# Two products start on kept sums that ScalarE writes into PSUM, and two quarter sums of x come from accumulating transfers

## The chip, the cores and the metric

The kernel runs on one core of one Trainium2 chip. The metric is the device time of one execution in microseconds (us). The profile names the core's engines PE (TensorE's matmuls), PEld (its weight loads), DVE (VectorE), ACT (ScalarE), POOL (GpSimd) and SP (SyncE, which here issues transfers and waits). "Idle before" an instruction is the time for which its engine had nothing to do just ahead of it.

## The reference

```python
def reference(x, itok_B_3_7, L0_cond_weight, L1_cond_A, L1_cond_B):
    # x (8, 512, 2048), weight (8, 2048, 2048), A (8, 2048, 16), B (8, 16, 2048), ids (8,)
    w = L0_cond_weight[ids]
    x = x + jnp.einsum('bsi,boi->bso', x, w)
    Bx = jnp.einsum('bni,bri->bnr', x, L1_cond_B[ids])
    x = x + jnp.einsum('bnr,bor->bno', Bx, L1_cond_A[ids])      # SCALING is 1
    return x
```

So for each of eight batches there is one product of 512 tokens by 2048 by 2048 with a weight that the batch's id picks, a residual, and a correction of rank 16.

## The kernel before

**Seven products in place of eight.** A batch's x and weight are cut into quadrants, and the batch is computed by a scheme of the Strassen-Winograd kind: seven products P1 to P7 of sums of quadrants. The output rows are walked in eight tiles j of 128 features. One product of one j is a *unit*, so a batch has 56 units. Units 0 to 31 are group 1 (P1, P5, P6, P4 for each j), units 32 to 55 are group 2 (P2, P7, P3 for each j). The residual is folded in by adding an identity block to the weights.

**A unit.** Each factor is split into a high and a low part of a short float type, and a unit is 24 matmuls of 128x128 by 256 tokens: 16 of `w_hi` against `form_hi` and `form_lo` (L784), then 8 of `w_lo` against `form_hi` (L790). It collects in one of four PSUM banks, `tb[u % 4]`. A unit's 512 KB of weights come by one transfer from SP, seven units ahead. VectorE forms the sum of two weight tiles or adds the identity (`w_raw<-w_raw`, 3 or 4 units ahead), ScalarE writes the high part (`w_hi<-w_raw`, L325, two units ahead), VectorE the low part (`w_lo<-w_raw,w_hi`, one unit ahead).

**Forms of x.** The left factors are seven forms of x, split into `form_hi[0..6]` and `form_lo[0..6]`, each in two pieces of 128x1024. Quarters of x are loaded into `x_raw`: A11 and A12 live in `x_first`, A21 and A22 in a part of `kept`. For the forms of P7 and P3, VectorE computes s3 = A21 + A11 and u = A22 + A12, each 128x1024 and in place, and s4 = s3 - u. ScalarE splits s3 at step 4 (8 in the first batch) for piece 0 and at step 19 for piece 1.

**Sums that are kept.** From the units of group 1, q11, q21 and q12 are made and kept in SBUF (`kept`). In group 2 VectorE adds a finished bank to them: the output tile `y[j % 2]` gets q11 + P2, q12 - P7, q21 - P7 and q12 - P3 (L505 and L508). `y` is then stored by SP, multiplied by B on PE (`bx`, four matmuls after steps 38, 41, ...), and reused two j later, once the store has landed (`stored`). In the next batch the correction is made on PE (`ta`), copied to `y` by ScalarE and added to the output by an accumulating transfer that POOL issues (`add_out`, L488; `added` tells of its landing). So `y[0]` and `y[1]` go to j = 0 and 1 of group 2 only when the last corrections of the batch before have landed.

**Order.** Every engine runs its own list, written out by step u in its `row` function, and waits for semaphores in that order. A late entry holds up all behind it on that engine. In step u ScalarE's list has last `split_w(b, u + 2)`, which waits until PE is through with the high part of unit u. The four banks turn with u, so unit u needs the bank of unit u - 4 read out.

## Time and profile before

| | us |
|---|---|
| median of 3 runs | 1443.03 |
| lowest, highest | 1434.88, 1443.92 |
| the profiled execution's own time | 1443.03 |
| its span from first to last instruction | 1441.3 |

The profiled execution is the median one, and 1.7 us of it lie outside the span. Busy times of the engines overlap, so they do not add up to the span.

### The profile page before, as it was taken

The page shows a single profiled execution, that of the slowest core. Times are in us where ns is not written, and L with a number is a line of the kernel's source. Part 1 is how long each engine was busy: PE and PEld are TensorE (multiplying, and loading weights), DVE is VectorE, ACT ScalarE, POOL GpSimd, SP SyncE. Part 2 cuts the span into 40 slices and gives each one's busy share as a digit, 9 for nine tenths or more (in the row PEclk, how much of TensorE's full clock was granted, in tenths as well). Part 3 has the DMA queues.
Part 4 walks back from the last instruction along what each step waited for, and adds up shares of the span by engine and source line. Part 5 has one row for each costly group of instructions (what it writes and reads, how often), then busy time and mean ns, then how long its engine had stood idle before and what let it go on. Part 6 is the DMA issues. An engine that isn't in the chain of part 4 may idle for free.

```text
span 1441.3 us, 28891 instructions
## 1 busy us (share of the span) xinstructions
PE 1396.8 (97%) x11136; PEld 1371.4 (95%) x11136; DVE 1346.4 (93%) x1749; ACT 758.2 (53%) x880; POOL 55.6 (4%) x67
## 2 busy tenths in 40 slices
PE   4999999999999999999999999999999999999995
PEld 4999999999999999999999999999999999999994
DVE  6899999999999999998999999999999999999785
ACT  4345555555555555555555555555555565555452
POOL 0000000000000000000000000000000000000001
PEclk8999999999999999999999999999999999999997
DMA  6777878988799987998879988799878998788833
GB/s 235 242 226 239 270 254 261 280 268 286 236 284 266 286 268 225 293 268 286 266 220 297 264 283 260 232 279 277 277 253 248 282 278 268 252 261 251 255 117 117
DMA packets 111400, 367.84 MB, mean 255 GB/s; under 512 B 11936, under 2 KB 25248, under 8 KB 111264
## 3 DMA queue, kind: packets, MB, share of 16 engines
q1 hardware_dynamic: 103200, 336.64, 69.2%
q0 software_dynamic: 8064, 29.36, 12.5%
q8 instruction: 89, 1.46, 0.4%
q14 instruction: 47, 0.39, 0.1%
HBM read 303.04 MB, written 62.91 MB: 254 GB/s over the span
## 4 chain that ended last, share of the span: by engine, by line
PE 84%; DVE 7%; issue 2%; DMA 2%; POOL 0%; ACT 0%; SPq 0%; POOLq 0%; DVEq 0%; ACTq 0%
PE tb L784 52%; PE tb L790 27%; PE bx L737 3%; DVE w_lo L508 2%; DVE w_raw L505 2%; DMA outT<-y 2%; PE ta L750 2%; DVE form_lo L508 1%; DVE y_lo L508 1%; DVE kept L505 1%; DVE y L508 0%; POOL kept L500 0%; DVE b_parts L508 0%; SPq L207 0%; DVE t_parts L508 0%
## 5 line engine op out<-in xcount | busy, mean ns | idle before, releaser
L784 PE MATMUL tb<-form_hi,w_hi 128*128 128x256 f32 x3584 | 882.5, 284 | 17.8 <-ACT w_hi L325 13.8
L784 PE MATMUL tb<-form_lo,w_hi 128*128 128x256 f32 x3584 | 881.8, 284 | 0.0
L325 ACT ACTIVATE w_hi<-w_raw 128x1024 fp32r<-128x1024 f32 x448 | 474.4, 1059 | 574.0 <-PE tb L784 454.5
L784 PEld LDWEIGHTS tb<-form_hi,w_hi 128*128 128x128 f32 x3584 | 689.5, 192 | 23.4 <-ACT w_hi L325 10.5
L784 PEld LDWEIGHTS tb<-form_lo,w_hi 128*128 128x128 f32 x3584 | 689.8, 192 | 5.5
L508 DVE TENSOR_TENSOR w_lo<-w_raw,w_hi 128x1024 fp32r<-128x1024 f32 x448 | 548.8, 1225 | 8.6 <-ACT w_hi L325 7.3
L790 PE MATMUL tb<-form_hi,w_lo 128*128 128x256 f32 x3584 | 509.1, 285 | 11.2 <-DVE w_lo L508 10.6
L790 PEld LDWEIGHTS tb<-form_hi,w_lo 128*128 128x128 f32 x3584 | 462.8, 192 | 17.5 <-DVE w_lo L508 15.9
L505 DVE TENSOR_TENSOR w_raw<-w_raw 128x1024 f32<-128x1024 f32 x256 | 313.5, 1224 | 0.0
L488 POOL DMA_DIRECT2D outT<-y x56 | 48.6, 869 | 1298.1 <-ACT y L325 1298.1
L325 ACT ACTIVATE y_hi<-y 128x1024 fp32r<-128x1024 f32 x56 | 59.3, 1058 | 43.4 <-PE bx L737 43.4
L508 DVE TENSOR_TENSOR form_lo<-kept,form_hi 128x1024 fp32r<-128x1024 f32 x62 | 76.0, 1226 | 0.2
L508 DVE TENSOR_TENSOR y_lo<-y,y_hi 128x1024 fp32r<-128x1024 f32 x56 | 68.8, 1228 | 0.0
L325 ACT ACTIVATE y<-ta 128x1024 f32<-128x1024 f32 x56 | 57.5, 1026 | 20.5 <-PE ta L750 20.5
L325 ACT ACTIVATE form_hi<-kept 128x1024 fp32r<-128x1024 f32 x62 | 65.0, 1048 | 1.8 <-DVE kept L508 1.7
L508 DVE TENSOR_TENSOR form_lo<-x_first,form_hi 128x1024 fp32r<-128x1024 f32 x48 | 58.7, 1225 | 5.6 <-ACT form_hi L325 5.6
L325 ACT ACTIVATE form_hi<-x_first 128x1024 fp32r<-128x1024 f32 x50 | 52.3, 1046 | 12.7 <-DMA x_first<-xT 9.1
L505 DVE TENSOR_TENSOR w_raw<-w_raw,eye 128x128 f32<-128x128 f32 x192 | 55.5, 289 | 3.5 <-DMA w_raw<-wT 3.5
L505 DVE TENSOR_TENSOR y<-tb,kept 128x256 f32<-128x256 f32 x56 | 23.9, 426 | 33.8 <-DMA outT<-y 33.8
L737 PE MATMUL bx<-y_hi,b_parts 128*128 128x512 f32 x128 | 50.3, 393 | 3.0 <-DVE y_lo L508 3.0
L737 PE MATMUL bx<-y_lo,b_parts 128*128 128x512 f32 x128 | 50.7, 396 | 0.0
L508 DVE TENSOR_TENSOR y<-kept,tb 128x256 f32<-128x256 f32 x112 | 47.3, 423 | 0.7 <-PE tb L790 0.6
(44 smaller groups left out, 496.8 us busy)
## 6 DMA issues: line engine op xcount, KB each, us to landing
w_raw<-wT SPq DMA_DIRECT2D x448, 512.0 KB, 5.0
kept<-xT SPq DMA_DIRECT2D x62, 512.0 KB, 5.8
outT<-y SPq DMA_DIRECT2D x56, 512.0 KB, 6.8
outT<-y POOLq DMA_DIRECT2D x56, 512.0 KB, 7.7
x_first<-xT SPq DMA_DIRECT2D x48, 512.0 KB, 6.2
a_raw<-aT SPq DMA_DIRECT2D x56, 128.0 KB, 5.7
outT<-kept SPq DMA_DIRECT2D x8, 512.0 KB, 4.9
y<-xT SPq DMA_DIRECT2D x2, 512.0 KB, 8.1
```

The costliest lines, as they stand in the source:

```text
L325: return nc.scalar.activation(out, in_, COPY)
L488: nc.gpsimd.dma_start(out_pair(b, j), y[j % 2][:, :], accum_op=ADD).then_inc(added[j % 2], 16)
L505: return nc.vector.tensor_tensor(out, a, b, ADD)
L508: return nc.vector.tensor_tensor(out, a, b, SUB)
L737: last = nc.tensor.matmul(bx[:, :], b_parts[:, h * P:(h + 1) * P], part_[:, h * TOKENS:(h + 1) * TOKENS], start=j == 0 and h == 0 and n == ...
L750: last = nc.tensor.matmul(ta[:, h * TOKENS:(h + 1) * TOKENS], a_parts[:, h * P:(h + 1) * P], t_parts[:, :], start=True, stop=True)
L784: last = nc.tensor.matmul(out, w_hi[u % 2][:, k * P:(k + 1) * P], x[:, k * HALF_TOK:(k + 1) * HALF_TOK], start=k == 0 and n == 0, stop=False)
L790: last = nc.tensor.matmul(out, w_lo[u % 2][:, k * P:(k + 1) * P], form_hi[f][:, k * HALF_TOK:(k + 1) * HALF_TOK], start=False, stop=k == K ...
```

## The change

Four things are changed.

1. **Seeds.** For P2 and P3 of each j, ScalarE copies the kept sum (q11 or q12, 128x256) from SBUF into the bank ahead of the unit (`seed`), and the unit's first matmul no longer clears the bank, so that the product is added to what stands there. `seed(b, u + 1)` stands in step u. It waits until the bank's last user (unit u - 3) has been read out, and PE waits for it (`seeded`).
2. **Reading out.** The bank of P2 or P3 then holds the output itself. ScalarE copies it to `y` (`evict_seeded`), in place of VectorE's addition or subtraction. With it the wait for `stored` or `added` of that `y` goes from VectorE's list to ScalarE's for P2.
3. **Sums of x.** s3 and u come from accumulating transfers that POOL issues (`add_x`): A21 += A11 and A22 += A12, straight from x in DRAM. VectorE's two additions for each piece and SP's loads of A11 for them are gone, and s4 is formed with the other sign, so that P3 is added.
4. **POOL's list** has `add_x` of piece 0 ahead of the batch's `add_out`, and that of piece 1 between the third and the fourth.

The semaphores `evicted` and `x_op_done` are counted anew.

```diff
                         load_w(u + AHEAD, this if u + AHEAD < UNITS else after)
                     if u == 3 and first:
                         sp.wait_ge(x_op_done, 12)
-                        for quad in (A11, A21, A12, A22):
+                        for quad in (A21, A22, A12):
                             load_x(b, quad, 0)
                     if u == 3 and prev:
                         store(b - 1, OT - 1)
...
                         if b * OT - OT + j >= 2:
                             sp.wait_ge(a_ready, b * OT - OT + j - 1)
                         load_a(before, j)
-                    if u == 6:
-                        sp.wait_ge(x_op_done, x_op(b, "s3", 0))
-                        load_x(b, A11, 1)
                     if u == 10:
-                        sp.wait_ge(x_op_done, x_op(b, "a22_a12", 0))
+                        sp.wait_ge(x_op_done, x_op(b, "lo2", 0))
                         load_x(b, A12, 1)
                     if u == 14:
                         sp.wait_ge(x_op_done, x_op(b, "s4", 0))
...
                         load_x(b, A22, 1)
                     if more:
                         if u == 18:
-                            sp.wait_ge(x_op_done, x_op(b, "s3", 1))
+                            sp.wait_ge(x_op_done, x_op(b, "lo2", 0))
                             load_x(b + 1, A11, 0)
                         if u == 26:
                             sp.wait_ge(x_op_done, x_op(b, "s4", 1))
...
                             load_x(b + 1, A21, 0)
                         if u == 51:
                             sp.wait_ge(x_op_done, x_op(b, "lo6", 1))
-                            load_x(b + 1, A11, 0)
                             load_x(b + 1, A22, 0)
                         if u == 50:
                             load_a(this, 0)
...
                 act.wait_ge(unit_done, b * UNITS + u + 3)
                 copy(q11[:, at(j)], tb[u % 4][:, 0:HALF_TOK]).then_inc(p1_copied, 1)
+            def seed(b, u):
+
+                j, kind = unit(u)
+                j4, kind4 = unit(u - 4)
+                if kind4 == "P1":
+                    act.wait_ge(p1_copied, b * OT + j4 + 1)
+                elif kind4 in ("P2", "P3"):
+                    act.wait_ge(seed_evicted, b * SEEDS + seeds(u - 4))
+                else:
+                    act.wait_ge(evicted, b * EVICTS + evicts(u - 4))
+                copy(tb[u % 4][:, 0:HALF_TOK], (q11 if kind == "P2" else q12)[:, at(j)]).then_inc(seeded, 1)
+
+            def evict_seeded(b, u):
+
+                j, kind = unit(u)
+                act.wait_ge(unit_done, b * UNITS + u + 3)
+                if kind == "P2" and b < LAST and j >= 2:
+                    act.wait_ge(stored[j % 2], 16 * (b * 4 + j // 2))
+                elif kind == "P2" and 0 < b < LAST:
+                    act.wait_ge(added[j % 2], 16 * (b * 4))
+                elif kind == "P3" and b == LAST:
+                    act.wait_ge(evicted, b * EVICTS + 24 + 2 * j + 2)
+                n = 0 if kind == "P2" else 2
+                copy(y_of(b, j)[:, n, :], tb[u % 4][:, 0:HALF_TOK]).then_inc(seed_evicted, 1)
+
             def split_form(f, piece, raw):
                 copy(form_hi[f][:, part(piece)], raw[:, :]).then_inc(x_hi_ready, 1)
...
             def split_y(b, j):
-                act.wait_ge(evicted, b * UNITS + 24 + 4 * j + 4)
+                act.wait_ge(evicted, b * EVICTS + 24 + 2 * j + 2)
+                act.wait_ge(seed_evicted, b * SEEDS + 2 * j + 2)
                 if not isinstance(b, int) or b * OT + j > 0:
                     act.wait_ge(bx_done, b * OT + j)
                 copy(in_four(y_hi), y_of(b, j)).then_inc(y_hi_ready, 1)
...
                 for u in range(UNITS):
                     if u > 0 and unit(u - 1)[1] == "P1":
                         copy_p1(b, u - 1)
+                    if u > 0 and unit(u - 1)[1] in ("P2", "P3"):
+                        evict_seeded(b, u - 1)
+                    if prev and u == 0:
+                        evict_seeded(b - 1, UNITS - 1)
+                    if u + 1 < UNITS and unit(u + 1)[1] in ("P2", "P3"):
+                        seed(b, u + 1)
                     if prev and u == 1:
                         split_y(b - 1, OT - 1)
                         split_b(b - 1, OT - 1)
...
                         split_form(1, piece, x_raw[A12])
                     if u == (8 if first else 4) or u == 19:
                         piece = int(u == 19)
-                        act.wait_ge(x_op_done, x_op(b, "s3", piece))
+                        act.wait_ge(s3_added, 16 * (b * 2 + piece + 1))
                         form_free(b, -2)
                         split_form(6, piece, x_raw[A21])
                     if u == (14 if first else 12) or u == 27:
...
             pool.wait_ge(ones_ready, 1)
             nc.gpsimd.affine_select(eye[:, :], eye[:, :], [[-1, P]], mybir.AluOpType.is_equal, 0.0,
                                     base=0, channel_multiplier=1).then_inc(eye_ready, 1)
-            for b in range(BATCH - 1):
-                for j in range(OT):
-                    add_out(b, j)
+            def add_x(b, piece):
+
+                for quad, other, done in ((A21, A11, s3_added), (A22, A12, u_added)):
+                    pool.wait_ge(x_loaded[quad], 16 * (b * 4 + 1 + piece))
+                    nc.gpsimd.dma_start(x_raw[quad][:, :], xT[bass.ds(b, 1), other, piece, :, :]
+                                        .rearrange("b p n -> p (b n)"), accum_op=ADD).then_inc(done, 16)
+
+            for b in range(BATCH):
+                add_x(b, 0)
+                for j in range(3 if b > 0 else 0):
+                    add_out(b - 1, j)
+                add_x(b, 1)
+                for j in range(3, OT if b > 0 else 3):
+                    add_out(b - 1, j)
             for n, tile in enumerate(range(TAIL_TURN - 1, 2 * OT, TAIL_TURN)):
                 pool.wait_ge(tail_scalar, n + 1)
                 nc.gpsimd.tensor_tensor(tail_y(tile), in_four(tail_sb(n)), tail_y(tile), ADD).then_inc(tail_pool, 1)
...
                     sub(nu[:, :], bank(u), q11[:, at(j)]).then_inc(evicted, 1)
                 if kind == "P4":
                     add(q21[:, at(j)], bank(u), nu[:, :]).then_inc(evicted, 1)
-                if kind == "P2":
+                if kind == "P7":
                     y_home(b, prev, j)
-                    add(c_tile(b, j, 0), bank(u), q11[:, at(j)]).then_inc(evicted, 1)
-                if kind == "P7":
                     sub(c_tile(b, j, 3), bank(u), q12[:, at(j)]).then_inc(evicted, 1)
                     sub(c_tile(b, j, 1), q21[:, at(j)], bank(u)).then_inc(evicted, 1)
-                if kind == "P3":
-                    sub(c_tile(b, j, 2), q12[:, at(j)], bank(u)).then_inc(evicted, 1)
             def evict_p5(b, u):
                 j, kind = unit(u)
-                dve.wait_ge(evicted, b * UNITS + 3 * j + 1)
+                dve.wait_ge(evicted, b * EVICTS + 3 * j + 1)
                 sub(q12[:, at(j)], nu[:, :], bank(u)).then_inc(evicted, 1)
             def split_form(f, piece, raw):
...
                 first = not prev
                 for u in range(UNITS):
                     if u > 0:
-                        if unit(u - 1)[1] in ("P6", "P4", "P2", "P7", "P3"):
+                        if unit(u - 1)[1] in ("P6", "P4", "P7"):
                             evict(b, u - 1, prev)
-                    elif prev:
-                        evict(b - 1, UNITS - 1, prev)
                     if prev and u == 2:
                         split_b(b - 1, OT - 1)
                         split_y(b - 1, OT - 1)
...
                         split_a(b - 1, A_LO[u])
                     if u == (5 if first else 1) or u == 17:
                         piece = int(u == 17)
-                        for quad in (A11, A21):
-                            dve.wait_ge(x_loaded[quad], 16 * (b * 4 + 1 + piece))
-                        add(x_raw[A21][:, :], x_raw[A21][:, :], x_raw[A11][:, :]).then_inc(x_op_done, 1)
                         dve.wait_ge(x_hi_ready, x_hi_op(b, "hi2", piece))
                         split_form(1, piece, x_raw[A12])
                     if u == (9 if first else 5) or u == 21:
                         piece = int(u == 21)
                         dve.wait_ge(x_hi_ready, x_hi_op(b, "hi7", piece))
                         split_form(6, piece, x_raw[A21])
-                        dve.wait_ge(x_loaded[A22], 16 * (b * 4 + 1 + piece))
-                        add(x_raw[A22][:, :], x_raw[A22][:, :], x_raw[A12][:, :]).then_inc(x_op_done, 1)
                     if u == (13 if first else 9) or u == 25:
                         piece = int(u == 25)
-                        dve.wait_ge(x_op_done, x_op(b, "a22_a12", piece))
-                        sub(x_raw[A22][:, :], x_raw[A21][:, :], x_raw[A22][:, :]).then_inc(x_op_done, 1)
+                        dve.wait_ge(s3_added, 16 * (b * 2 + piece + 1))
+                        dve.wait_ge(u_added, 16 * (b * 2 + piece + 1))
+                        sub(x_raw[A22][:, :], x_raw[A22][:, :], x_raw[A21][:, :]).then_inc(x_op_done, 1)
                     if u == (15 if first else 13) or u == 29:
                         piece = int(u == 29)
                         dve.wait_ge(x_hi_ready, x_hi_op(b, "hi3", piece))
...
             def bank_free(b, u):
-                if not isinstance(b, int) or b * UNITS + u >= 4:
-                    if unit(u - 4)[1] == "P1":
+                if unit(u)[1] in ("P2", "P3"):
+                    pe.wait_ge(seeded, b * SEEDS + seeds(u))
+                elif b * UNITS + u >= 4:
+                    if unit(u - 4)[1] in ("P2", "P3"):
+                        pe.wait_ge(seed_evicted, (b * SEEDS if u >= 4 else b * SEEDS - SEEDS) + seeds(u - 4))
+                    elif unit(u - 4)[1] == "P1":
                         pe.wait_ge(p1_copied, b * OT + unit(u - 4)[0] + 1)
                     else:
-                        pe.wait_ge(evicted, (b * UNITS if u >= 4 else b * UNITS - UNITS) + evicts(u - 4))
+                        pe.wait_ge(evicted, (b * EVICTS if u >= 4 else b * EVICTS - EVICTS) + evicts(u - 4))
             def product(b, u):
                 kind = unit(u)[1]
...
                     for n, x in enumerate((form_hi[f], form_lo[f])):
                         last = nc.tensor.matmul(out, w_hi[u % 2][:, k * P:(k + 1) * P],
                                                 x[:, k * HALF_TOK:(k + 1) * HALF_TOK],
-                                                start=k == 0 and n == 0, stop=False)
+                                                start=k == 0 and n == 0 and kind not in ("P2", "P3"), stop=False,
+                                                skip_group_check=True)
                 last.then_inc(hi_used, 1)
                 pe.wait_ge(w_lo_ready, b * UNITS + u + 1)
                 for k in range(KT):
                     last = nc.tensor.matmul(out, w_lo[u % 2][:, k * P:(k + 1) * P],
                                             form_hi[f][:, k * HALF_TOK:(k + 1) * HALF_TOK],
-                                            start=False, stop=k == KT - 1)
+                                            start=False, stop=k == KT - 1, skip_group_check=True)
                 last.then_inc(unit_done, 1)
             def row(b, prev, more):
```

On ScalarE, in group 2 around the end of P2 of j = 3 (steps 41 to 43). `y_hi` and `b_parts` are the split of a finished output tile and of B, `tb<-kept` is a seed, `y<-tb` the reading out. Before:

```order
L325 ACTIVATE w_hi<-w_raw 128x1024 [waits w_formed,w_lo_ready,hi_used] x2
L325 ACTIVATE y_hi<-y 128x1024 [waits bx_done,evicted]
L325 ACTIVATE b_parts<-b_raw 128x8x16
L325 ACTIVATE form_hi<-x_first 128x1024 [waits unit_done,x_loaded0]
L325 ACTIVATE w_hi<-w_raw 128x1024 [waits w_loaded2,w_lo_ready,hi_used]
```

And now:

```order
L333 ACTIVATE y<-tb 128x256 [waits stored1,unit_done]
L333 ACTIVATE tb<-kept 128x256 [waits evicted]
L333 ACTIVATE y_hi<-y 128x1024 [waits bx_done,seed_evicted,evicted]
L333 ACTIVATE b_parts<-b_raw 128x8x16
L333 ACTIVATE form_hi<-x_first 128x1024 [waits unit_done,x_loaded0]
L333 ACTIVATE w_hi<-w_raw 128x1024 [waits w_loaded2,w_lo_ready,hi_used]
L333 ACTIVATE tb<-kept 128x256 [waits seed_evicted]
```

The wait for the landing of a store now stands ahead of the seed of P3, the splits of the step and the high part of the weights of unit 44.

On POOL, from the first batch on; `x_loaded2` and `x_loaded3` tell of A21 and A22. Before:

```order
L493 AFFINE_SELECT eye<-eye 128x128 [waits ones_ready]
L488 DMA outT<-y 128x1024 [waits stored0,ta_copied]
L488 DMA outT<-y 128x1024 [waits stored1,ta_copied]
```

And now, from the second batch's turn on:

```order
L540 DMA kept<-xT 128x1024 [waits x_loaded2]
L540 DMA kept<-xT 128x1024 [waits x_loaded3]
L529 DMA outT<-y 128x1024 [waits stored0,ta_copied]
L529 DMA outT<-y 128x1024 [waits stored1,ta_copied]
L529 DMA outT<-y 128x1024 [waits stored0,ta_copied]
L540 DMA kept<-xT 128x1024 [waits x_loaded2]
L540 DMA kept<-xT 128x1024 [waits x_loaded3]
L529 DMA outT<-y 128x1024 [waits stored1,ta_copied]
```

Four accumulating transfers have been added to the eight of a batch, and the two of piece 1 come between the third and the fourth.

On VectorE, at the start of group 2. Before:

```order
L508 TENSOR_TENSOR kept<-kept 128x1024 [waits x_loaded3,x_loaded2]
L505 TENSOR_TENSOR y<-tb,kept 128x256 [waits added0,unit_done]
L505 TENSOR_TENSOR w_raw<-w_raw,eye 128x128 [waits w_loaded2]
L508 TENSOR_TENSOR w_lo<-w_raw,w_hi 128x1024 [waits unit_done,w_hi_ready]
L505 TENSOR_TENSOR w_raw<-w_raw 128x1024 [waits w_formed,w_loaded1]
L508 TENSOR_TENSOR y<-tb,kept 128x256 [waits unit_done]
L508 TENSOR_TENSOR y<-kept,tb 128x256
```

And now:

```order
L560 TENSOR_TENSOR kept<-kept 128x1024 [waits x_loaded3,x_loaded2]
L557 TENSOR_TENSOR w_raw<-w_raw,eye 128x128 [waits w_loaded2]
L560 TENSOR_TENSOR w_lo<-w_raw,w_hi 128x1024 [waits unit_done,w_hi_ready]
L557 TENSOR_TENSOR w_raw<-w_raw 128x1024 [waits w_formed,w_loaded1]
L560 TENSOR_TENSOR y<-tb,kept 128x256 [waits added0,unit_done]
L560 TENSOR_TENSOR y<-kept,tb 128x256
```

The addition after P2 is gone, and the wait for `added0` stands at P7, a unit later.

## Rows read from the trace of the kernel before

**Rows 1.** The page: its span and the engines' busy time, share and instructions

```profile
span 1441.3 us, 28891 instructions
PE 1396.8 (97%) x11136; PEld 1371.4 (95%) x11136; DVE 1346.4 (93%) x1749; ACT 758.2 (53%) x880; POOL 55.6 (4%) x67
```

**Rows 2.** Who PE waited for from 60 to 1415: us in total, times, longest

```profile
PE tb L790 <- DVE w_lo L508: 4.8, 12, 0.6
```

**Rows 3.** Seven stretches of 174 us from 60 to 1278: busy time of each engine, summed

```profile
sum 1218.00, PE 1212.55 PEld 1192.37 DVE 1171.31 ACT 658.61 POOL 42.56; mean PE 173.22 PEld 170.34 DVE 167.33 ACT 94.09 POOL 6.08
```

**Rows 4.** Timeline of PE at one of its holes: start us, length us, line, what

```profile
570.68 0.28 PE L784 MATMUL tb<-form_hi,w_hi 128*128 128x256 f32 x1
570.80 0.28 PE L784 MATMUL tb<-form_lo,w_hi 128*128 128x256 f32 x1
571.69 1.21 PE L790 MATMUL tb<-form_hi,w_lo 128*128 128x256 f32 x8 [0.61 <-DVE w_lo L508]
```

**Rows 5.** Groups by line and shape: out<-in, count, busy us, mean ns, idle before

```profile
L505 DVE TENSOR_TENSOR y<-tb,kept 128x256 f32<-128x256 f32 x56 | 23.9, 426 | 33.8 <-DMA outT<-y 33.8
L508 DVE TENSOR_TENSOR y<-kept,tb 128x256 f32<-128x256 f32 x112 | 47.3, 423 | 0.7 <-PE tb L790 0.6
L505 DVE TENSOR_TENSOR kept<-kept,x_first 128x1024 f32<-128x1024 f32 x32 | 39.1, 1222 | 0.0
L325 ACT ACTIVATE kept<-tb 128x256 f32<-128x256 f32 x64 | 23.9, 373 | 0.0
L325 ACT ACTIVATE a_parts<-a_raw 128x256 fp32r<-128x256 f32 x56 | 22.7, 406 | 0.0
```

**Rows 6.** Who VectorE waited for over the span: us in total, times, longest

```profile
DVE y L505 <- DMA outT<-y: 33.8, 20, 3.1
```

**Rows 7.** The page's DMA queues: packets, MB, share of 16 engines' span

```profile
q1 hardware_dynamic: 103200, 336.64, 69.2%
q0 software_dynamic: 8064, 29.36, 12.5%
```

**Rows 8.** Stretches of the fourth batch: length, busy by engine, PEclk, DMA share, GB/s

```profile
584.00:656.00 72.00, 72.00 (x592) 71.47 (x591) 68.89 (x88) 39.92 (x47) 5.55 (x7) 1.00 0.94 279
596.00:608.00 12.00, 12.00 (x100) 11.91 (x100) 11.94 (x16) 6.72 (x9) 0.77 (x2) 1.00 0.99 311
704.00:716.00 12.00, 11.93 (x92) 11.37 (x92) 11.37 (x17) 5.54 (x7) 0.00 (x0) 1.00 0.90 305
```

**Rows 9.** Timeline of VectorE, fourth batch: the addition after P2 of j = 0, 3

```profile
650.30 0.42 DVE L505 TENSOR_TENSOR y<-tb,kept 128x256 f32<-128x256 f32 x1 [1.62 <-DMA outT<-y]
...
678.30 0.42 DVE L505 TENSOR_TENSOR y<-tb,kept 128x256 f32<-128x256 f32 x1 [2.48 <-DMA outT<-y]
```

**Rows 10.** Timeline of PE: first matmul of units 34, 43 and 44

```profile
650.85 0.28 PE L784 MATMUL tb<-form_hi,w_hi 128*128 128x256 f32 x1
...
679.25 0.28 PE L784 MATMUL tb<-form_hi,w_hi 128*128 128x256 f32 x1
...
682.13 0.28 PE L784 MATMUL tb<-form_hi,w_hi 128*128 128x256 f32 x1
```

**Rows 11.** Timeline of ScalarE in step 42 of the fourth batch

```profile
676.64 1.06 ACT L325 ACTIVATE y_hi<-y 128x1024 fp32r<-128x1024 f32 x1 [1.01 <-PE bx L737]
677.61 0.29 ACT L325 ACTIVATE b_parts<-b_raw 128x128 fp32r<-128x128 f32 x1
677.81 1.04 ACT L325 ACTIVATE form_hi<-x_first 128x1024 fp32r<-128x1024 f32 x1
678.76 1.04 ACT L325 ACTIVATE w_hi<-w_raw 128x1024 fp32r<-128x1024 f32 x1
```

**Rows 12.** Fourth batch's third `add_out`; us to landing of it, A21 (issued 592.0), weights (596.7)

```profile
595.44 0.86 POOL L488 DMA_DIRECT2D outT<-y  x1 [11.11 <-ACT y L325]
outT<-y POOLq DMA_DIRECT2D x1, 512.0 KB, 8.7
...
kept<-xT SPq DMA_DIRECT2D x1, 512.0 KB, 4.8
...
w_raw<-wT SPq DMA_DIRECT2D x1, 512.0 KB, 7.7
```

**Rows 13.** ScalarE at step 19, PE at the start of unit 21

```profile
607.32 1.05 ACT L325 ACTIVATE form_hi<-kept 128x1024 fp32r<-128x1024 f32 x1
608.26 1.05 ACT L325 ACTIVATE w_hi<-w_raw 128x1024 fp32r<-128x1024 f32 x1
...
611.63 0.28 PE L784 MATMUL tb<-form_hi,w_hi 128*128 128x256 f32 x1
```

**Rows 14.** ScalarE in the first batch, waiting for A12; PE's waits up to 60

```profile
45.28 1.06 ACT L325 ACTIVATE form_hi<-x_first 128x1024 fp32r<-128x1024 f32 x1 [6.73 <-DMA x_first<-xT]
...
PE tb L784 <- ACT w_hi L325: 13.8, 2, 10.5
```

24 lines of the change are left out of this document (16 added, 8 removed).

## The prediction, made before the changed kernel was run

> **What bounds the kernel now.** I read the page's first part first. PE is busy for 1396.8 of 1441.3 us and VectorE for 1346.4, ScalarE for 758.2 [rows 1]. Two engines look full, so the next question is which of them is late for the other. From 60 to 1415 us PE waits 12 times for `w_lo` of VectorE, 4.8 us in all and never longer than 0.6 [rows 2]. So PE sets the pace, and VectorE with its 93% is nearly always just in time. A busy PE can still hide holes, since a matmul's row lasts 0.28 us and the next begins 0.12 us later [rows 4]: the hole there lasts from 570.80 to 571.69, 0.89 in place of 0.12, so 0.77 are lost where the row says 0.61. Over seven batch-long stretches PE is idle for 1218.00 - 1212.55 = 5.45 us [rows 3]. The timeline has some 22 holes there, counting those that no semaphore is named for, and with 0.16 hidden in each, 3.5 us come on top. **All that steady work can give back is about 9 us**, 0.6% of the time. The rest outside is the start and the tail.
>
> The third resource is the transfers. In the fourth batch the 16 DMA engines are busy for 0.94 of the 72 us from 584 to 656 and for 0.99 from 596 to 608 [rows 8], though VectorE's list shows no wait there for weights.
>
> **What leaves VectorE.** P2's addition, 64 in the kernel, 426 ns; P3's subtraction, 64, 423 ns (the row of 112 holds those of P7 too); s3 and u, 32 of 1222 ns [rows 5]. That is 27.3 + 27.1 + 39.1 = 93.5 us, and VectorE falls to 1253, or 87%. On the path this is worth only what PE waits for VectorE: the 9 us above. I take all of them, since each hole comes after a pile of 1.2 us pieces on VectorE of which one goes; if the holes stay, the gain is 0. What is late next, once VectorE is not, is ScalarE's list and the landings.
>
> **What ScalarE takes on.** 128 readings out of a bank at 373 ns (the nearest row copies the same shape from PSUM to SBUF), 47.7 us. A write into PSUM is not in the trace; its bounds are 373 ns and the 406 ns of a copy of that width within SBUF [rows 5], 47.7 to 52 us for 128. The sum is about 98 us and ScalarE comes to 856, 59%: hidden, as long as the order within the list holds nothing up. For the seeds' price the Trainium skill (ScalarE: Activation LUTs, Step-by-step: what each stage is for) says that ScalarE reaches PSUM faster than SBUF. By it a seed would be no dearer than the smaller of the two bounds; no row of this case shows such a write.
>
> **The order within ScalarE's list** is where I expect the gain to be paid back. A seed stands one unit ahead of its use, 2.88 us. But the seed of P3 stands behind the reading out of P2, and that now waits for the old `y` to be stored or added to. VectorE waited 20 times for this, 33.8 us in all, up to 3.1 [rows 6]. PE did not notice, as a late addition delays nobody at once. Three places per batch have it: j = 0, 3 and 7.
> - j = 0, fourth batch: the landing lets VectorE go at 650.30 [rows 9]. From there 0.27 (start to start) to the seed, 0.36 for it and 0.06 for the semaphore is 650.99, and PE wanted its bank at 650.85 [rows 10]. That costs 0.15 us. I take 0.2, with 0.1 for the seed of unit 38, which waits behind the splits of step 36.
> - j = 3: the landing lets go at 678.30 [rows 9]; the seed of unit 43 is there at 679.0, in time for 679.25 [rows 10]. Behind it stand `y_hi` 0.97, `b_parts` 0.20, `form_hi` 0.95 and `w_hi` 0.95 from start to start [rows 11], and then the seed of unit 44: 678.30 + 0.54 + 3.07 + 0.42 = 682.3 against 682.13. That costs 0.2.
> - j = 7 has the same shape with a store issued at about 708, where transfers are busy for 0.90 [rows 8]. A load of A11 ahead of it goes and an accumulation beside it comes; I take 0.3.
>
> With six batches for the first place and seven for the others, 6 x 0.3 + 7 x 0.2 + 7 x 0.3 = **5.3 us**. Bounds are 0, if stores land 0.5 us earlier than now, and 20 landings x 2 = 40 us, if they land 2 us later.
>
> **What the transfers take on.** An accumulation costs the engines 12.5% of 1441.3 us over 56 = 3.2 us each, a plain transfer of the same 512 KB 69.2% of 1441.3 over 336.64 MB, times 0.52, = 1.55 us [rows 7]. The nearest row adds into DRAM, not into SBUF; adding into SBUF may be cheaper, down to the plain 1.55. Per batch four accumulations come and two plain loads go: 12.9 - 3.1 = 9.8 us of engine time. A batch lasts 174 us, so the mean share rises by 0.056. The two of piece 1 fall into the stretch with 0.94. Its 67.7 busy us of 72 become 74.1, 2.1 more than there are; at the plain price they would be 70.8 and fit. Weights ordered at 596.7 landed after 7.7 us [rows 12]. They are ordered seven units ahead and wanted three or four units ahead, so they have some 3.5 units of 2.88 us, 10 us. I let this excess go unpaid in the forecast and keep it as a rival.
>
> Here a rule speaks against the change: the Trainium skill (DMA: Bandwidth & Descriptors, SWDGE vs HWDGE vs iDMA) has each DMA engine take turns between the software queue and the hardware ones. The third `add_out` took 8.7 us [rows 12], where its share of engine time is 3.2, and by that rule weights would wait in turn as long as the software queue has work; that is the third rival below, and no term of this sum.
>
> **Waiting for s3.** ScalarE now waits for an accumulation in step 19. A21, issued at 592.0, is there at 596.8 in the fourth batch; its accumulation queues behind `add_out`, issued at 595.44 and landed 8.7 us later, at 604.2 [rows 12], and lands 2.6 to 5 us after that, at 606.8 to 609.2. The split of s3 ran at 607.32 and the `w_hi` behind it ended at 609.3, for a unit that began at 611.63 [rows 13]. So 2.3 us of slack stand against up to 1.9 of delay. I take 0.4 per batch (0 to 1.5) for seven batches, **2.8 us**. In the first batch A21 is now loaded first, but A12 stays third in the queue, and ScalarE's wait until 45.28 [rows 14] stays; an accumulation beside it may add up to 1.5, I take 0.5. POOL's `add_out` from the fourth on are issued up to 4 us later, and their next user is 20 us away. At the tail ScalarE's copy takes the place of VectorE's, 0.05 us shorter, and the split behind it has no engine to cross: -0.2.
>
> **Sum.** Of the profiled execution, 1443.03: -9 + 5.3 + 2.8 + 0.5 - 0.2 = -0.6, so **1442 us**. The profiled execution is the median of the runs, so nothing is converted.
>
> **Rivals.**
> 1. *The whole 9 us come* and no seed is late: landings come no later and the stores are issued earlier, as VectorE is. For it: 0.5 us less would do, and over the span transfers take 82% of the engines [rows 7]. Against it: at two places the forecast's chains end 0.15 us and more behind PE [rows 9, 10]. 1443 - 9 = 1434. Chance 0.25.
> 2. *ScalarE stands behind landings*: y's store or addition lands 2 us later than now at the three places of seven batches. It decides from about 0.3 us of delay on. Each of the 20 waits then costs its 2 us on PE, since nothing between P2's end and P3's start gives way: 1442 + 40 - 5 = 1477. For it: 0.94 of the engines are taken where j = 0 waits [rows 8]. Against it: the software queue's own additions have no neighbour at that time. Chance 0.07; half of that delay, 1457 to 1460, 0.05.
> 3. *Transfers become the bound*: the excess of 2.1 us in each of seven batches reaches PE through late weights, 15 us, and 1442 + 15 = 1457. It needs the full 3.2 us for an accumulation into SBUF, and weights more than 3 us later than now. Chance 0.08.
> 4. *The start closes too*: PE's second wait for ScalarE in the first batch, 13.8 - 10.5 = 3.3 us, goes. Against it: ScalarE's row names A12's landing, and A12 is still third in the queue [rows 14]. 1434 - 3 = 1431. Chance 0.04.
>
> My forecast has the remaining 0.51. A time within 1% of 1443, which is 1428.6 to 1457.5, is about what a measurement of this kernel can't tell from no change. Faster by more takes the fourth rival and 2 us of luck: 0.03. Slower by more takes the second or the third at their upper halves: 0.15. Within 1%: 0.82. The range goes from the first rival's 1434, less 1, to the third's 1457.
>
> **What would show it.** In the changed trace VectorE should be busy for 1253 us and ScalarE for 856. PE's waits for `w_lo` should be gone but for the start; new ones should name ScalarE (`tb`, the seeds) at units 34, 44 and 55 and `w_hi` near unit 21, 0.1 to 0.5 us each. The software queue's share should rise from 12.5% to about 19.6%; less than 16.5% would mean that accumulating into SBUF is nearly as cheap as a plain load. Weights landing over 11 us after their issue, with VectorE waiting for them, would be rival 3. Holes of PE of over 1 us at the three places would be rival 2. The prediction is wrong if PE's work itself changes, as by a lower clock or a slower first matmul on a seeded bank, which no row of before can show.

## The result, and the profile after

| | changed kernel | kernel before, in the same runs |
|---|---|---|
| median | 1429.62 us | 1441.45 us |
| lowest, highest | 1428.88, 1430.42 (4 runs) | 1434.88, 1443.92 (4 runs) |
| span of the profiled execution | 1428.7 us | 1441.3 us |

The ratio is 0.9929, with a 95% interval from 0.9903 to 0.9955. Between the medians the changed kernel is faster by 11.8 us; the ratio puts it at 0.7%, with an interval that reaches from 6.5 to 14 us. (In the later groups of runs the kernel before had medians of 1439.5 to 1440.5, so 10 to 11 us is as good a figure.) The forecast was 1442 with a range from 1433 to 1457, so the time lies below the range. The nearest of the rivals in number are the fourth (1431) and the first (1434).

The page's first part answers to [rows 1], the sum over the seven stretches to [rows 3], and the queues to [rows 7]:

```profile
span 1428.7 us, 29122 instructions
PE 1388.4 (97%) x11136; PEld 1367.4 (96%) x11136; DVE 1282.1 (90%) x1589; ACT 830.1 (58%) x1136; POOL 84.3 (6%) x99
```

```profile
sum 1218.00, PE 1216.91 PEld 1201.18 DVE 1127.43 ACT 727.91 POOL 68.41; mean PE 173.84 PEld 171.60 DVE 161.06 ACT 103.99 POOL 9.77
```

```profile
q1 hardware_dynamic: 100896, 328.25, 67.2%
q0 software_dynamic: 12672, 46.14, 18.0%
```

PE's idle time in those 1218 us fell from 5.45 to 1.09. VectorE has 160 pieces fewer, as counted ahead (64 + 64 + 32), and ScalarE 256 more. Who PE still waits for between 60 and 1405 us (us in total, times, longest; before it was [rows 2]) is one line, and it is a new one, the seeds:

```profile
PE tb L829 <- ACT tb L333: 0.9, 4, 0.3
```

**Where the time came from.** The start of each unit's first matmul gives each batch's length. Before, the first batch took 188.5 us and batches 1 to 7 together 1218.5. Now they take 186.1 and 1208.3. The piece behind the last batch is 23.9 us in both. So 10.2 us come from steady work, 2.4 from the start, nothing from the tail. The two profiled executions are 12.6 us apart, the medians 11.8.

(Numbered batches count from 0, so batches 1 to 7 are the steady work, and the fourth batch is batch 3.) For the steady part I took, for each of the 56 units, the shortest time it has in any of batches 1 to 7 of either kernel, and called stretched what a unit takes beyond that. Over these batches this is 13.3 us before and 3.1 after. Before, it sat mostly in unit 7 (4.8 us), in unit 3 (1.6) and in units 38 to 53 of group 2 (5.6, of which 0.8 in unit 38). Units 3 and 7 now have none and units 39 to 53 only 0.2; what is left is at units 36 to 38 (2.8), nearly all of it new.

**The new wait.** ScalarE and PE in the fourth batch at units 34 to 38 (start us, length us, engine, line, what, idle before it and who ended it):

```profile
643.87 0.39 ACT L333 ACTIVATE y<-tb 128x256 f32<-128x256 f32 x1 [1.50 <-DMA outT<-y]
644.15 0.38 ACT L333 ACTIVATE tb<-kept 128x256 f32<-128x256 f32 x1
644.46 1.02 ACT L333 ACTIVATE y<-ta 128x1024 f32<-128x1024 f32 x1
...
653.81 0.39 ACT L333 ACTIVATE y<-tb 128x256 f32<-128x256 f32 x1 [2.35 <-DMA outT<-y]
654.09 0.38 ACT L333 ACTIVATE tb<-kept 128x256 f32<-128x256 f32 x1
...
656.49 1.04 ACT L333 ACTIVATE w_hi<-w_raw 128x1024 fp32r<-128x1024 f32 x1
657.44 0.37 ACT L333 ACTIVATE tb<-kept 128x256 f32<-128x256 f32 x1
```

```profile
654.52 0.39 PE L829 MATMUL tb<-form_hi,w_hi 128*128 128x256 f32 x1 [0.33 <-ACT tb L333]
...
657.86 0.39 PE L829 MATMUL tb<-form_hi,w_hi 128*128 128x256 f32 x1 [0.21 <-ACT tb L333]
```

At j = 0 ScalarE stands 1.50 us for a landing. Behind that wait stands its copy `y<-ta`, the last correction of the batch before, which feeds POOL's last `add_out`. It starts at 644.46 instead of as soon as `ta` is done, so that addition is issued later and lands at 653.7, and j = 1 waits 2.35 us for it. The seed for unit 37 then stands ready at 654.47 and PE had idled 0.33 us. One unit later it is the same again, 0.21, behind the chain of splits; this second one, the seed of unit 38, was in the forecast's list at 0.1 us per batch. So the forecast's mechanism exists, and the larger part of it was not where I had placed it.

### The profile page after: what moved, and what is told of

The parts are those of the page before. It is cut to its first block, busy times and chain, and to the rows that moved or that the text cites. A ratio compares the mean times of both kernels' runs of the same rounds, so it can differ in the third digit from the quotient of the medians.

```text
span 1428.7 us, 29122 instructions
## 1 busy us (share of the span) xinstructions
PE 1388.4 (97%) x11136; PEld 1367.4 (96%) x11136; DVE 1282.1 (90%) x1589; ACT 830.1 (58%) x1136; POOL 84.3 (6%) x99
## 4 chain that ended last, share of the span: by engine, by line
PE 76%; issue 12%; DMA 4%; ACT 2%; POOL 2%; DVE 1%; POOLq 0%; ACTq 0%; DVEq 0%
PE tb L829 47%; PE tb L836 24%; PE bx L778 4%; DMA outT<-y 4%; PE ta L791 1%; POOL outT L529 1%; ACT y L333 1%; POOL kept L540 0%; ACT w_hi L333 0%; ACT form_hi L333 0%; POOL kept L552 0%; DVE w_lo L560 0%; ACT tb L333 0%; ACT y_hi L333 0%; DVE form_lo L560 0%
## 5 line engine op out<-in xcount | busy, mean ns | idle before, releaser
L836 PE MATMUL tb<-form_hi,w_lo 128*128 128x256 f32 x3584 | 504.0, 283 | 5.5 <-DVE w_lo L560 5.5
L333 ACT ACTIVATE y<-tb 128x256 f32<-128x256 f32 (+1 forms) x116 | 44.9, 387 | 40.7 <-DMA outT<-y 35.4
L540 POOL DMA_DIRECT2D kept<-xT x32 | 30.7, 958 | 609.6 <-DMA kept<-xT 609.6
L557 DVE TENSOR_TENSOR w_raw<-w_raw,eye 128x128 f32<-128x128 f32 x192 | 54.6, 285 | 10.7 <-DMA w_raw<-wT 10.6
```

The lines of the kernel that those rows point to most:

```text
L333: return nc.scalar.activation(out, in_, COPY)
L540: nc.gpsimd.dma_start(x_raw[quad][:, :], xT[bass.ds(b, 1), other, piece, :, :] .rearrange("b p n -> p (b n)"), accum_op=ADD).then_inc(done ...
L557: return nc.vector.tensor_tensor(out, a, b, ADD)
L836: last = nc.tensor.matmul(out, w_lo[u % 2][:, k * P:(k + 1) * P], form_hi[f][:, k * HALF_TOK:(k + 1) * HALF_TOK], start=False, stop=k == K ...
```

## The experiments

The kernel before was timed again with each group of experiments. It had medians of 1439.64 us beside four kernels (seeds alone, accumulating transfers alone, VectorE loaded, the changed kernel with A12 first), 1440.53 beside four more (P2 or P3 alone, the two with late stores) and 1439.45 beside the rest, with 17 to 28 runs each. Each ratio is against the runs of its own group; a difference taken across groups carries about 1 us of doubt. The letters in the expectations are those of the theories as each text states them.

**Seeds without the accumulating transfers** (`evict_seeded` and `seed` stay; s3 and u are VectorE's again):

```diff
-                        act.wait_ge(s3_added, 16 * (b * 2 + piece + 1))
+                        act.wait_ge(x_op_done, x_op(b, "s3", piece))
...
+                        add(x_raw[A21][:, :], x_raw[A21][:, :], x_raw[A11][:, :]).then_inc(x_op_done, 1)
...
+                        add(x_raw[A22][:, :], x_raw[A22][:, :], x_raw[A12][:, :]).then_inc(x_op_done, 1)
```

> Seeds and ScalarE's reading out as in the changed kernel; s3 and u are formed by VectorE from loaded quarters as before. Theory A (what is gained in the batches is VectorE's lateness at single places, and each part of the change clears its own places): PE's holes of group 2 go, the hole of 0.8 us at step 6 of each batch stays, since it stands behind one of the additions of x; 6 us of the 12 are gained, 1435 to 1437, VectorE busy for 1292. Theory B (VectorE's load counts as a sum, and any relief of it is enough): 1431 to 1432. Theory C (the gain is the order of x's loads at the start): no gain in the batches, 1439 to 1441.

Measured: 1429.90, ratio 0.9933 [0.9917, 0.995]. That is the whole gain, level with the changed kernel. PE's idle time in the seven stretches is 0.48:

```profile
sum 1218.00, PE 1217.52 PEld 1201.75 DVE 1151.56 ACT 727.26 POOL 43.42; mean PE 173.93 PEld 171.68 DVE 164.51 ACT 103.89 POOL 6.20
```

The stretch of unit 7 went as well, though s3's sum is still VectorE's and stands just ahead of it. So it isn't so that each part of the change closes the holes of its own place.

**The accumulating transfers without the seeds:**

```diff
-                        if unit(u - 1)[1] in ("P6", "P4", "P7"):
+                        if unit(u - 1)[1] in ("P6", "P4", "P2", "P7", "P3"):
...
-                if unit(u)[1] in ("P2", "P3"):
-                    pe.wait_ge(seeded, b * SEEDS + seeds(u))
```

> s3 and u by accumulating transfers as in the changed kernel; VectorE adds the kept sums to P2 and P3 as before. Theory A: the holes at step 6 go, those of group 2 (0.2 to 0.6 us) stay: 1434 to 1437. Theory B: 1431 to 1433. Theory C (the start): 1439, all of it before 60 us. If the transfers' extra load costs anything it shows here without the seeds: over 1441.

Measured: 1435.48, ratio 0.9964 [0.9952, 0.9977]. Alone this part brings 4.2 us of the 1439.64. In its profiled execution, the slowest of its twelve (1440.31), units 3 and 7 are no longer stretched; those of group 2 are as before, but for unit 44, which has 4.5 us over the seven batches where it had 1.7. The two parts bring 9.7 and 4.2 us apart, 13.9 in sum, and 11.8 together in another group of runs. The intervals are too wide to say from this that they overlap; the kernels with A12 first, below, say it better.

**The changed kernel with VectorE loaded again.** The same number of pieces of 128x256 was put back, with no use for their result: one after each P2 and P3, three in a chain for each sum of x.

```diff
+                        if unit(u - 1)[1] in ("P2", "P3"):
+                            dve.wait_ge(unit_done, b * UNITS + u + 2)
+                            idle_work()
...
+                        for _ in range(3):
+                            idle_work()
```

> The changed kernel with idle work put back on VectorE where the removed additions stood: one addition of 128x256 from SBUF after each P2 and P3, and three in a row in place of each 128x1024 sum. Its results are not used. Theory A or B (VectorE's time is what was gained): PE's holes come back and the time goes to 1440 to 1443, VectorE busy for 1375. Rival (the gain is SP's or the transfers' order, or that VectorE no longer waits for landings): the time stays within 2 us of 1430.

Measured: 1435.91, ratio 0.9972 [0.996, 0.9985]. It is 6.0 us above the seeds alone in the same runs and 6.3 above the changed kernel, over half of the gain. VectorE's time matters, but 3.7 us of the gain stay, where I had expected none to, although its sum is back at that of before, 1346.4 us:

```profile
PE 1394.2 (97%) x11136; PEld 1370.1 (95%) x11136; DVE 1349.8 (94%) x1812; ACT 830.2 (58%) x1136; POOL 84.2 (6%) x99
```

**Only P2 seeded, and only P3 seeded** (sums of x on VectorE in both). With P3 alone the wait for `y`'s landing stays on VectorE; two places of its edit against the changed kernel:

```diff
-                    if u + 1 < UNITS and unit(u + 1)[1] in ("P2", "P3"):
+                    if u + 1 < UNITS and unit(u + 1)[1] in ("P3",):
...
+                if kind == "P2":
+                    add(c_tile(b, j, 0), bank(u), q11[:, at(j)]).then_inc(evicted, 1)
```

> Seed and reading out by ScalarE for P2 alone; P3 and the sums of x as before on VectorE. VectorE loses 27 us of work and also the wait for landings, 34 us. Theory D (what counts is that VectorE no longer stands behind landings): nearly all of the gain, 1430 to 1432. Theory B (its load as a sum): half of it, 1434 to 1436.

> Seed and reading out by ScalarE for P3 alone; P2 and its wait for the landing stay on VectorE. VectorE loses 27 us of work and keeps the wait. Theory D: little is gained, 1437 to 1440, and PE's holes at steps 7, 44 and 53 stay. Theory B: as much as with P2 alone, 1434 to 1436.

Measured: 1430.83, ratio 0.9936 [0.9918, 0.9954], and 1430.47, ratio 0.9935 [0.9913, 0.9957]. Each half of the seeds brings the whole gain of both. So the gain is not in proportion to the work taken from VectorE (B), and it does not hang on the landing wait's leaving VectorE (D): with P3 alone VectorE still has that wait. For P3 alone both theories had forecast less than was gained. VectorE's share with P3 alone is 93%, that of before:

```profile
PE 1388.9 (97%) x11136; PEld 1369.0 (96%) x11136; DVE 1326.7 (93%) x1685; ACT 794.6 (56%) x1008; POOL 55.6 (4%) x67
```

**P3 seeded, and VectorE's time in group 2 put back:** one idle piece of 128x256 after each P3.

```diff
+                        if unit(u - 1)[1] == "P3":
+                            dve.wait_ge(unit_done, b * UNITS + u + 2)
+                            idle_work()
```

> P3 alone seeded and read out by ScalarE, and an idle addition of 128x256 on VectorE after each P3, where its subtraction stood; its result is not used. VectorE's work in group 2 is again that of before, the seeds stay. Theory F (VectorE's lead over PE, lost at a landing, must be won back within group 2, and 0.34 us less per three units wins it): the holes at steps 44, 53 and 7 come back, 1436 to 1440. Rival (the seeds, the bank read out sooner, are what helps): 1430 to 1432.

Measured: 1439.62, ratio 1.0009 [0.9992, 1.0025]. All of the gain is gone. The seeds as such, a bank that starts filled and P3's reading out on ScalarE, bring nothing; the 0.33 us per tile of VectorE's time do. (The idle pieces also wait for P3's end, as the subtraction did; only 5 of the 63 had to, 2.1 us in all.) The profiled execution is the fastest of its twelve, 1435.60, and has 8.4 us of stretched units where P3 seeded without idle pieces has 1.4 and the kernel before 13.3.

**The same pieces, placed in group 1** (steps 24 to 31):

```diff
+                    if 24 <= u < 32:
+                        idle_work()
```

> P3 alone seeded and read out by ScalarE, and the same idle additions, eight per batch, on VectorE in steps 24 to 31 of group 1, where the traces show it 1.5 to 3.5 us ahead of PE. Their results are not used. Theory F: the same load at a place with lead costs nothing, 1430 to 1432. Theory B (VectorE's load as a sum): the same as with the idle work after P3.

Measured: 1434.29, ratio 0.9966 [0.9953, 0.9978]. VectorE is as busy as in the run before this one, 1346.1 against 1346.2 us:

```profile
PE 1390.8 (97%) x11136; PEld 1368.4 (96%) x11136; DVE 1346.1 (94%) x1749; ACT 794.1 (55%) x1008; POOL 55.5 (4%) x67
```

```profile
PE 1393.6 (97%) x11136; PEld 1369.8 (96%) x11136; DVE 1346.2 (94%) x1748; ACT 794.7 (55%) x1008; POOL 55.7 (4%) x67
```

In one group of runs, the same work in group 2 is 5.3 us dearer than in group 1. Against P3 seeded alone, which was timed in the group before, it costs 9.2 us in group 2 and 3.8 in group 1. I had expected next to nothing for group 1, and that was wrong: the pieces there take from the lead with which VectorE enters group 2, 3.3 us at step 30 without them and 1.2 with them. The landing wait of j = 0 then uses it up, and unit 38 is stretched by 2.9 us over the seven batches. The stretch of unit 7 stays away.

**Stores one step later, with the seeds and without:**

```diff
-Y_STORE = {36 + 3 * j: j for j in range(OT)}
+Y_STORE = {37 + 3 * j: j for j in range(OT)}
```

> The changed kernel with each store of an output tile issued one step (2.88 us) later. It doses the second rival: the landing that ScalarE waits for at the reading out of P2 comes 2.9 us later from j = 2 on. Theory (a seed late by its own delay less the slack of 0.5 to 2.9 us seen in the changed trace): at j = 3 and 7 one hole of 1 to 2.5 us each plus one behind it, less at the other j; 7 batches x 4 to 8 us = 30 to 55 us, 1460 to 1485. Rival (the later seeds catch up and PE hides it): under 1436.

> The kernel before with the same stores one step later. There the wait stands on VectorE, with no seed behind it. If a wait on ScalarE's list is dearer than the same on VectorE's, this one loses less than the changed kernel does by the same delay. Theory: VectorE waits 2.9 us longer at six places of a batch and has 7% of slack, 12 us per batch; it goes late by some 5 us: 1450 to 1465. Rival (VectorE takes it out of its slack): 1440 to 1444.

Measured: the changed kernel 1438.30, ratio 0.9988 [0.9976, 1.0]; the kernel before 1457.68, ratio 1.0118 [1.0098, 1.0139]. The delay costs 8.7 us with the wait on ScalarE (across two groups of runs; I had expected 30 to 55) and 17 with the wait on VectorE. Waits of the changed kernel with late stores, 60 to 1405 us:

```profile
ACT y L333 <- DMA outT<-y: 52.0, 35, 4.3
...
PE tb L829 <- ACT tb L333: 5.0, 11, 1.4
```

of the same kernel without the delay:

```profile
ACT y L333 <- DMA outT<-y: 35.4, 24, 2.4
```

and of the kernel before with late stores:

```profile
DVE y L505 <- DMA outT<-y: 49.8, 21, 5.5
...
PE tb L790 <- DVE w_lo L508: 18.0, 28, 1.8
```

The engines wait about equally long, 52.0 and 49.8 us, and PE's rows name ScalarE for 5.0 of it and VectorE for 18.0. What the delay added says more. ScalarE waits 16.6 us longer than in the changed kernel, and the stretched time of batches 1 to 7 rises from 3.1 to 8.7 us. VectorE waits 16.0 us longer than in [rows 6], and the stretched time rises from 13.3 to 30.7. So ScalarE passed on a third of the further wait and VectorE all of it. (The two profiled executions are the fastest and the slowest of their kernels, 1435.86 and 1462.78, so the contrast is somewhat too large.) My second rival had each delay of a landing passed on in full by ScalarE, 2 us for each of 20.

**A12 loaded first in the first batch,** in the changed kernel (shown), in the seeds alone, and in the kernel before (in both, A12 goes ahead of A11, A21 and A22):

```diff
-                        for quad in (A21, A22, A12):
+                        for quad in (A12, A21, A22):
```

> The changed kernel with A12 loaded first of the three quarters in the first batch, in place of third. Theory: PE's hole near 45 us is A12's landing alone; two transfers less ahead of it are 2.5 to 3 us, so the hole of 1.3 us goes and 1 to 1.5 us are gained, 1428. Rival: the hole only moves to the split of s3 at step 8, which now waits longer, and the time stays at 1429.6 or gets worse by 1 to 2 us.

> Seeds and reading out by ScalarE, the sums of x on VectorE, and A12 loaded first of the four quarters in the first batch. Theory: the accumulating transfers add nothing to the seeds (1429.9 without, 1429.6 with), and A12 first takes PE's hole near 45 us away: 1427, level with the changed kernel with A12 first. Rival: A21 and A11, which VectorE adds at step 5 here, now land last of the three and hold VectorE: 1429 to 1431.

> The kernel before with A12 loaded first of the four quarters and nothing else changed. The hole near 44 us was 3.4 us, with 1.5 us at the slow clock behind it. Theory: both go, 5 us, 1434 to 1437, and the rest of the difference to the changed kernel lies in the batches. Rival (the start's loss is set by something else, as the first sums of x): under 1.5 us.

Measured: 1427.17, ratio 0.9916 [0.99, 0.9933]; 1427.89, ratio 0.9925 [0.9907, 0.9943]; 1436.91, ratio 0.9979 [0.9965, 0.9993]. The order of the loads brings 2.0 to 2.5 us in each (for the first two across groups of runs; for the kernel before I had expected 5). The first batch takes 183.8 to 184.3 us in all three. The first of them is the fastest kernel of the study, 12.5 us under the kernel before. It isn't faster than the second by more than the intervals are wide, so with the seeds there the accumulating transfers bring nothing that these runs can tell.

## Why the prediction was wrong

**The reason found: a lead that is lost and can't be won back.** VectorE writes `w_lo` of a unit while PE is in the unit's first 16 matmuls. Its lead, how long its end lies ahead of PE's first `w_lo` matmul, is given here in us, in group 2 and on into the next batch:

| kernel, batches | unit 44 | 47 | 50 | 53 | next batch: 0 | 3 | 7 |
|---|---|---|---|---|---|---|---|
| before, 5th to 6th | 0.1 | 0.1 | 0.1 | 0.1 | 0.4 | 0.1 | 0.1 |
| P3 seeded, 4th to 5th | 0.1 | 0.4 | 0.6 | 0.6 | 1.4 | 1.2 | 0.4 |
| P3 seeded + idle pieces in group 2, 4th to 5th | 0.1 | 0.1 | 0.1 | 0.1 | 1.3 | 0.8 | 0.1 |
| changed, 5th to 6th | 1.4 | 1.4 | 1.4 | 1.2 | 1.4 | 2.4 | 2.5 |

A value of 0.1 is the semaphore alone: PE stood and waited, or nearly. Two instants of this, in the fourth batch. Before, VectorE and then PE:

```profile
702.45 1.24 DVE L508 TENSOR_TENSOR w_lo<-w_raw,w_hi 128x1024 fp32r<-128x1024 f32 x1
703.58 0.43 DVE L508 TENSOR_TENSOR y<-kept,tb 128x256 f32<-128x256 f32 x1
703.91 1.24 DVE L508 TENSOR_TENSOR w_lo<-w_raw,w_hi 128x1024 fp32r<-128x1024 f32 x1
...
703.74 0.62 PE L790 MATMUL tb<-form_hi,w_lo 128*128 128x256 f32 x3
```

`w_lo` ends at 703.69 and PE's matmul starts at 703.74. With P3 seeded the piece of 0.43 between two `w_lo` is missing, and the row counts two in one:

```profile
695.66 2.35 DVE L548 TENSOR_TENSOR w_lo<-w_raw,w_hi 128x1024 fp32r<-128x1024 f32 x2
...
697.43 0.76 PE L830 MATMUL tb<-form_hi,w_lo 128*128 128x256 f32 x5
```

The first of the two lasts about 1.2 us, to 696.9, and PE wants it at 697.43.

So before, the landings at j = 0 or 3 took VectorE's lead, and in group 2 three units of its work last as long as three of PE's or a little longer: the lead stayed at 0.1 to the end of the batch. Each piece that ran a little longer then made a small hole, and unit 7 of the next batch, which has `t_parts`, a `form_lo` and a sum of x ahead of it, made a larger one. With 0.33 us less per tile the lead comes back within the four tiles that are left. The small holes of units 47 to 53 and the one of unit 7 then go; what stays is the hole of unit 44 itself, right behind the landing wait, in the batches where that landing is late. More relief than that buys nothing, which is why either half of the seeds does what both do.

The batches of the kernel before show the same without any change. Where VectorE enters a batch with a lead of 1.4 us at unit 0, unit 7 is stretched by 0.1 us; with 1.0 by 0.5, with 0.7 by 0.8, and in the four batches with 0.4 or less by nearly 0.9. With P3 seeded the lead at unit 0 is 1.4 in all seven batches, and unit 7 is never stretched.

**By the forecast's own steps.** The forecast's sum was 1442.4 and the profiled execution took 1430.4. Of the 12.0 us between them the ceiling makes 4.3, the late seeds 2.2 (5.3 less the 3.1 that are still stretched), the wait for s3 2.8 and the start 2.9, less 0.2 for the tail, where nothing came.

*What bounds the kernel: right.* PE sets the pace, and VectorE is the one that is late for it. The run with idle pieces after P3 shows it.

*The ceiling of 9 us: the step that failed.* It is the largest of these terms, and both the forecast and the low end of the range rest on it. It was measured too low. Steady work gave back 10.2 us net and 13.3 were there. I had 22 holes, each 0.16 us longer than its row says. Two things were left out. First, a hole also costs something behind itself: eight `w_lo` matmuls take 572.74 - 571.69 = 1.05 us behind the hole of [rows 4], and 0.96 where there is none:

```profile
596.12 1.12 PE L836 MATMUL tb<-form_hi,w_lo 128*128 128x256 f32 x8
597.08 0.28 PE L829 MATMUL tb<-form_hi,w_hi 128*128 128x256 f32 x1
```

With it, 0.25 are hidden in each. 21 units are stretched by more than 0.2 us, 10.6 in all, and 5.45 + 21 x 0.25 = 10.7. Second, another 21 units are stretched by 0.1 to 0.2 us, 2.5 in all, and their holes are covered by the overlap of rows, so that no idle time shows them.

*VectorE falls to 1253, ScalarE comes to 856: both too far.* They are at 1282.1 and 830.1. The pieces were counted right. But rows overlap: of 0.43 us only 0.33 pass until the next starts (703.58 to 703.91 above), and of the 0.38 of a seed or a reading out 0.27 to 0.31. For ScalarE this is all: 71.9 us for 256 pieces is 0.28 each. For VectorE 0.1 us for each of 160 pieces makes 16 of the 29 us that are missing, and no run here shows where the other 13 are. It did not matter, as neither engine's sum was a term.

*A seed's price: right, near its lower bound.* The bounds were 373 and 406 ns:

```profile
L333 ACT ACTIVATE tb<-kept 128x256 f32<-128x256 f32 x128 | 48.3, 377 | 0.0
L333 ACT ACTIVATE y<-tb 128x256 f32<-128x256 f32 x112 | 42.5, 380 | 35.5 <-DMA outT<-y 35.4
```

A write into PSUM takes 377 ns, a reading out of it 380. The rule of the Trainium skill (ScalarE: Activation LUTs, Step-by-step: what each stage is for), that ScalarE reaches PSUM faster than SBUF, goes with this: 377 stands below the 406 of a copy within SBUF. That a seed is no dearer than the smaller bound, as I drew from it, is not borne out to the last: 377 is 4 ns above the 373 of [rows 5].

*Late seeds, 5.3 us: 2.8.* Most places missed. In batches 1 to 6 the seed of unit 34 (j = 0) was ready 0.4 to 1.1 us ahead of PE, and that of unit 55 (j = 7) at least 1.0. At j = 3 that of unit 43 was at least 0.45 ahead; that of unit 44 came just in time in the batch of the forecast, 0.05 us before PE's first matmul, which cost less than 0.1, and 0.16 to 1.6 ahead in the others. At j = 1, which I had not on the list, the seed of unit 37 was late in two batches, by 0.2 and 0.5 us, and that of unit 38, which I had at 0.1, in five, by 0.1 to 0.5. I had counted what stands right behind ScalarE's wait for a landing, the seeds, and not the copy `y<-ta` that feeds the next landing.

*Waiting for s3, 2.8 us: 0.* The wait is there and PE does not feel it:

```profile
590.52 1.23 POOL L540 DMA_DIRECT2D kept<-xT  x1
...
600.16 0.88 POOL L540 DMA_DIRECT2D kept<-xT  x1 [8.41 <-DMA kept<-xT]
```

```profile
602.20 1.06 ACT L333 ACTIVATE form_hi<-kept 128x1024 fp32r<-128x1024 f32 x1 [0.24 <-DMA kept<-xT]
```

The accumulation landed 11.7 us after its issue at 590.52, at 602.2. ScalarE stood 0.24 us, and `w_hi` behind the split ended at 604.21, for a unit 21 that began at 606.16. So the landing came 4.0 us ahead of that unit, where I had it between 4.8 and 2.4. Its place was forecast well, and only the price was not: by my own numbers the slack was larger than the longest delay, and the 0.4 per batch had no row behind it.

*The transfers: the upper bound was too high.* The software queue's share is 18.0%, not 19.6. That is 257 us of engine time; less 56 x 3.2 for the additions into DRAM, 78 are left for 32, **2.4 us each into SBUF**, between the plain 1.55 and the 3.2. The 16 DMA engines are now fuller in the stretch I feared for, 0.98 where [rows 8] has 0.94 (the same work now runs some 5 us earlier; from 579 to 651 it is 0.98 too):

```profile
584.00:656.00 72.00, 71.67 (x587) 70.93 (x586) 66.03 (x84) 41.11 (x53) 7.02 (x8) 1.00 0.98 290
```

Behind the start, weights took up to 13.2 us to land, before up to 9.9, and VectorE waited for them for 5.1 us in all from 60 to 1405, none of it seen by PE. So the third rival's condition came in part, and its price did not, since the lead of VectorE has to be used up first. By the rule of turns between queues of the Trainium skill (DMA: Bandwidth & Descriptors, SWDGE vs HWDGE vs iDMA) weights should wait longer while an accumulation runs; the 13.2 against 9.9 goes that way, though no run here separates it from the fuller engines.

*The start, +0.5: -2.4 in the profiles.* Around unit 6 of batch 0 the changed kernel gained 3.6 us: 2.15 because PE's hole there was shorter, 3.26 us before and 1.11 after, and 1.45 because of the clock. Against it its unit 0 took 11.9 us in place of 9.9 (10.0 to 10.9 in the other kernels, so both are outliers). Windows of the kernel before, around the start of unit 6 (columns as in [rows 8]; the clock is the figure ahead of the DMA share):

```profile
44.00:47.40 3.40, 0.17 (x2) 0.00 (x0) 0.08 (x1) 2.12 (x3) 0.00 (x0) 0.99 0.57 234
47.40:50.60 3.20, 3.17 (x15) 3.20 (x16) 3.20 (x3) 1.11 (x2) 0.00 (x0) 0.50 0.31 60
```

and of the changed one:

```profile
44.00:47.00 3.00, 1.91 (x16) 1.72 (x16) 0.09 (x1) 2.13 (x3) 0.77 (x1) 1.00 0.83 231
47.00:50.00 3.00, 2.98 (x25) 3.00 (x26) 3.00 (x4) 1.89 (x3) 0.00 (x0) 1.00 1.05 218
```

Behind the long hole the granted clock was 0.50, that is 1.2 GHz, and PE did 15 matmuls in 3.20 us; behind the short one it stayed at 1.00 and 25 went by in 3.00. Unit 6 so took 4.4 us in place of 2.95. But the hole's length isn't shown to be the change's. With A12 third in the queue the first batch took 185.3 to 189.9 us in the nine other kernels of that order, among them 185.3 with the seeds alone, whose start has the loads of before. The fourth rival's place exists, and the load order is what takes it reliably. That its 1431 is the number nearest to the measurement is in part luck: it needed a short hole at the start.

*The range.* The lower end was the first rival less 1 us. It rested on the ceiling, and a ceiling read too low makes both the forecast and the low end too high. With 13.3 in its place the forecast's own sum would have been 1438, and the first rival 1430. The measurement is there too, though not by that road alone: 3.1 us of new delays were nearly made up by 2.4 at the start. That 0.25 was given to that rival, and 0.51 to a sum in which small delays eat a gain, is the second mistake: 8.6 us of costs were put on ScalarE's list at places whose slack I had read from a trace in which VectorE was late.

**Unit 44.** With the accumulating transfers alone it is stretched by 4.5 us, while its neighbours are as before. It is the first to feel the landing at j = 3, and there VectorE waited 3.5, 3.3 and 3.4 us in three batches, where in the kernel before it waited 3.1 once and otherwise at most 2.6. In both kernels unit 44 is stretched in the batches where this wait is 2.5 us or more, and not where it is 2.2 or less. The trace is that of the slowest of twelve executions, so it isn't shown that the transfers are what makes these landings late.

**What stays open.** What makes the hole at unit 6 shorter in some executions than in others, and why the landings at j = 0 and 3 come at different times from batch to batch.

## What to carry to other kernels

Where one engine follows another with both nearly full, the follower's lead at each place is the thing to read, not its share: a piece of 0.33 us per tile decided over 9 us where the lead could just not be regained, some 4 us where it could be, and more relief than that was worth nothing. The waits of a full engine, above all for a landing, belong on the list that has slack, and what stands behind them there, and feeds the next landing, has to be counted too. A ceiling for what holes can give back has to be taken from the time between starts of equal units against the fastest of them, as idle times leave out what overlapping rows hide.
